# Patch embedding in chunks of 128 features, with four pixel buffers and a new order of loads

**Profile.** The page is one execution under the profiler, slowest core; times in us unless marked ns, Lnnn a source line. Parts: engine busy times, 40 slices in busy tenths (PEclk is TensorE's granted clock), DMA queues, the critical chain, the costliest instruction groups (busy, mean ns, idle before and its releaser), DMA issues.

```text
span 1093.5 us, 29046 instructions
## 1 busy us (share of the span) xinstructions
PE 875.4 (80%) x10136; PEld 782.5 (72%) x10137; DVE 719.3 (66%) x2288; ACT 471.1 (43%) x916; POOL 498.2 (46%) x820
## 2 busy tenths in 40 slices
PE   0678398787869999478898888888883499999994
PEld 0667387677768888467787777877773399999993
DVE  5456666766776666357788887888877265655652
ACT  0114144434443333145555555555553155555552
POOL 4942234333343333724564655546556034344443
PEclk9879655555555555555555555555555599999997
DMA  8546201121110000000010000001002323333332
GB/s 207 147 138 172 83 1 45 43 87 43 43 51 0 0 0 1 1 2 2 11 32 9 13 10 27 14 9 31 11 11 76 95 38 53 52 53 54 51 55 26
DMA packets 29358, 49.13 MB, mean 45 GB/s; under 512 B 5495, under 2 KB 22426, under 8 KB 29282
## 3 DMA queue, kind: packets, MB, share of 16 engines
q1 hardware_dynamic: 16344, 35.05, 11.3%
q0 software_dynamic: 11136, 9.55, 6.3%
q10 hardware_dynamic: 1834, 3.95, 1.4%
HBM read 33.81 MB, written 13.50 MB: 43 GB/s over the span
## 4 chain that ended last, share of the span: by engine, by line
PE 37%; issue 23%; POOL 19%; DVE 10%; DMA 6%; ACT 2%; SPq 1%; POOLq 1%; DVEq 0%; ACTq 0%
PE ps_s L1421 10%; POOL p_lo L594 9%; PE ps_q L1302 6%; PE ps_q L1436 4%; PE ps_o L1436 3%; DMA pixT<-in_pixT 3%; POOL routed L653 3%; PE ps_q L1231 2%; DVE mpad L1067 2%; PE ps_o L1310 2%; PE ps_v L1317 2%; PE ps_a L1346 1%; POOL rstd_s L628 1%; POOL stream L637 1%; DMA w_center<-in_w_center 1%
## 5 line engine op out<-in xcount | busy, mean ns | idle before, releaser
L594 POOL TENSOR_TENSOR p_lo<-probs,p_hi 81x243 f16<-81x243 f32 x256 | 164.7, 674 | 187.3 <-ACT probs L754 186.2
L1302 PE MATMUL ps_q<-aT,w_qk 96*128 96x81 f16 x2304 | 169.4, 271 | 40.5 <-DVE aT L1010 26.3
L1302 PEld LDWEIGHTS ps_q<-aT,w_qk 96*128 96x128 f16 x2304 | 158.2, 145 | 53.1 <-DVE aT L1010 30.4
L1421 PE MATMUL ps_s<-xs,w 97*128 97x256 f16 (+1 forms) x1008 | 120.4, 279 | 6.8 <-DVE xs L1186 4.8
L1361 PE MATMUL ps_q<-values,p_hi 81*81 81x33 f16 x768 | 110.7, 224 | 8.0 <-POOL p_lo L594 4.2
L1421 PEld LDWEIGHTS ps_s<-xs,w 97*128 (+1 forms) x1008 | 99.5, 100 | 23.4 <-issue 8.8
L1361 PEld LDWEIGHTS ps_q<-values,p_hi 81*81 81x81 f16 x768 | 106.0, 174 | 12.9 <-issue 5.5
L1363 PE MATMUL ps_q<-values,p_lo 81*81 81x17 f16 x768 | 108.6, 212 | 0.0
L1363 PEld LDWEIGHTS ps_q<-values,p_lo 81*81 81x81 f16 x768 | 103.6, 175 | 0.0
L1190 DVE TENSOR_TENSOR hs<-h,hs 128x512 f16<-128x512 f32 x84 | 55.4, 685 | 64.2 <-ACT hs L816 64.2
L668 POOL DMA_INDIRECT out<-ys,picked x56 | 87.0, 1553 | 17.7 <-issue 17.1
(11 more groups left out here) (223 smaller groups left out, 2009.8 us busy)
## 6 DMA issues: line engine op xcount, KB each, us to landing
w_whole<-in_e SPq DMA_DIRECT2D x16, 576.0 KB
pix<-in_pix SPq DMA_DIRECT2D x16, 367.5 KB
pixT<-in_pixT SPq DMA_DIRECT2D x16, 367.5 KB, 4.6
picked<-routed SPq DMA_DIRECT2D x28, 194.0 KB, 2.4
w_center<-in_w_center SPq DMA_DIRECT2D x5, 576.0 KB, 11.9
out<-stream SPq DMA_DIRECT2D x4, 486.0 KB
routed<-padding SPq DMA_DIRECT2D x9, 194.0 KB, 5.3
w_qk<-in_qk ACTq DMA_DIRECT2D x2, 576.0 KB
```

The lines of the kernel that those rows point to most:

```text
L594: last = tt(p_lo[:, p, r], probs[:, r], p_hi[:, p, r], ALU.subtract)
L1302: last = pe.matmul(ps_q[:, (a * GROUPS + g) * SEQ:(a * GROUPS + g + 1) * SEQ], w_qk16[:, block, w, c, a, g, :], aT[:, p, x, c, :], start=( ...
L1421: last = pe.matmul(bank[:, m * WIDE:(m + 1) * WIDE], w1[0:k, bass.ds(first + at, 128)], xs[0:k, p, x, c, :], start=(i == 0), stop=(i == le ...
```

**Timings so far.**

| | before |
|---|---|
| time, median of 3 (lowest to highest) | 1095.91 us (1091.46 to 1099.83) |
| the profiled execution's own time | 1095.36 us |
| its span | 1093.5 us |
| busy share PE / DVE / POOL / ACT | 80% / 66% / 46% / 43% |
| chain that ended last: PE / issue / POOL / DVE / DMA | 37% / 23% / 19% / 10% / 6% |
| mean DMA rate over the span | 45 GB/s |

**Computes.**

```python
x5 = jnp.concatenate([x] + _shifts(x), axis=-1)     # x and its 4 one-pixel shifts
tokens = _patchify(x5, 16)                          # (32, 49, 16*16*5*3)
mu = jnp.mean(tokens, axis=-1, keepdims=True)
var = jnp.mean(jnp.square(tokens - mu), axis=-1, keepdims=True)
ln = (tokens - mu) * jax.lax.rsqrt(var + 1e-3) * gamma + beta
h = jnp.einsum('bnf,fd->bnd', ln, W) + b            # d = 192
h = jnp.concatenate([h, txt], axis=1)               # 81 tokens of 192
h = h + attention(layernorm(h))
h = h + attention_and_experts(layernorm(h))
```

**Patch.** The features are cut into chunks of 128 (6 of the center and 2 of the border, the second half empty) in place of 96, so a pair takes 8 chunks in place of 10. There are four buffers each of pix and pixT, and the products alternate over four PSUM banks. The fold is shared out: ACT scales slice 0, POOL slice 3 and the border, DVE adds slices 1, 4 and 2, and matmuls wait for the fold chunk by chunk. The offset row and the column sums are now matmuls over the weights. Factors are worked out for pairs 0-7, 8-13 and 14-15 in place of two halves, results are moved four pairs (then two) at a time, attention weights are loaded behind pair 8, text behind the last pixels, routing tables behind the first expert's weights. POOL splits the second block's attention weights in steps 1 to 3 of the first block.

```diff
+KE = 128
+DEEP = 4
+BATCHES = ((0, 8), (8, 14), (14, 16))
+MOVES = ((0, 4), (4, 8), (8, 12), (12, 14))
+LATE = (14, 16)
...
             for s in ARRIVAL:
                 sp.dma_start(w_center[:, s], t["w_center"][:, s]).then_inc(shift_in[s], 16)
...
-                    sp.wait_ge(pix_used, k - 1)
-                    sp.wait_ge(emb_ps, k - 1)
-                sp.dma_start(pix[:, p, :], t["pix"][k]).then_inc(pix_in[p], 16)
+            for k in range(PAIRS):
+                p = k % DEEP
+                if k >= DEEP:
+                    sp.wait_ge(emb_ps, k - DEEP + 1)
                 sp.dma_start(pixT[:, p, :, :], t["pixT"][k]).then_inc(pixT_in[p], 16)
...
+                if k >= DEEP:
+                    sp.wait_ge(pix_used, k - DEEP + 1)
+                sp.dma_start(pix[0:KC, p, :], t["pix"][k, 0:KC]).then_inc(pix_in[p], 16)
+                sp.dma_start(pix[KC:PAIR, p, :], t["pix"][k, KC:PAIR]).then_inc(pix_in[p], 16)
+                if k == 8:
+                    for b in range(BLOCKS):
+                        sp.dma_start(w_qk[:, b], t["qk"][b]).then_inc(attn_in, 16)
...
+            sp.dma_start(stream[PATCHES:SEQ, :, :], t["txt"]).then_inc(text_in, 16)
+            for first, last in MOVES:
+                move(sp, first, last, 0, emb_moved[0])
+            move(sp, *LATE, 0, moved_late[0])
...
             load_expert(0)
+            for name, tile in (("affine", affine), ("gate", w_gate), ("before", before), ("iota", iota),
+                               ("region", region), ("dest", dest), ("padding", padding), ("jota", jota)):
+                sp.dma_start(tile[:], t[name]).then_inc(route_in, 16)
...
             reciprocal_root(0)
...
             reciprocal_root(1)
+            for i in range(3):
+                weight_low(0, i)
+            reciprocal_root(2)
...
+                if known is not None and 1 <= known <= 3:
+                    weight_low(1, known - 1)
...
+            for c in range(CENTER_CHUNKS):
+                at = shift_chunk(0, c)
+                nc.scalar.activation(w_scaled[:, 0, c], w_center[:, 0, c], ACT.Copy, scale=gain[:, at:at + 1])\
+                    .then_inc(scaled_act, 1)
...
+            add_shift(1, w_scaled[:, 0], w_scaled[:, 0], summed)
+            dve.wait_ge(scaled_pool, 1)
+            add_shift(4, w_scaled[:, 1], w_scaled[:, 1], summed)
+            dve.wait_ge(summed, 2 * CENTER_CHUNKS)
+            nc.vector.tensor_tensor(w_scaled[:, 0], w_scaled[:, 0], w_scaled[:, 1], ALU.add).then_inc(summed, 1)
+            dve.wait_ge(summed, 2 * CENTER_CHUNKS + 1)
+            add_shift(2, w_fold, w_scaled[:, 0], folded)
...
+            for k in range(early + 1, middle):
+                statistics(k)
+                finish(k - early - 1, k - early)
+            factors(slice(*BATCHES[1]))
+            for k in range(middle, PAIRS):
+                statistics(k)
+                finish(k - early - 1, k - early)
+            factors(slice(*BATCHES[2]))
+            finish(PAIRS - early - 1, early)
             dve.wait_ge(rstd_ready, 2)
+            finish(*BATCHES[1])
+            dve.wait_ge(rstd_ready, 3)
+            finish(*BATCHES[2])
...
+            def offset(s, c, first=False):
+                at = shift_chunk(s, c)
+                rows = w_center[:, s, c, :] if s < SHIFTS else w_halo[:, c, :]
+                pe.matmul(ps_v[0:PAIR, DIM:2 * DIM], shift[:, at:at + 1].to_broadcast([KE, PAIR]), rows,
+                          start=first, stop=False)
...
+            for k in range(PAIRS):
+                pe.wait_ge(pixT_in[k % DEEP], 16 * (k // DEEP + 1))
+                if k >= DEEP:
+                    pe.wait_ge(emb_raw, k - DEEP + 1)
                 for c in range(FEATURE_CHUNKS):
+                    if k == 0 and c < CENTER_CHUNKS:
+                        pe.wait_ge(folded, c + 1)
...
+                    last = pe.matmul(embedded(k), pixT[:, k % DEEP, c, :], w_fold[:, c, :],
                                      start=(c == 0), stop=(c == FEATURE_CHUNKS - 1))
```

More of the change, by code:

```diff
@@ L34 @@
 COPIED = SHIFTS * CENTER
-CENTER_CHUNKS = CENTER // KC
-FEATURE_CHUNKS = FEATURES // KC
+KE = 128
+CENTER_CHUNKS = CENTER // KE
+HALO_CHUNKS = -(-HALO // KE)
+FEATURE_CHUNKS = CENTER_CHUNKS + HALO_CHUNKS
+DEEP = 4
 PAIR = 2 * PATCHES
@@ L94, in build @@
         tick = sb("tick", [1, 1])
-        gain = sb("gain", [KC, SHIFTS * CENTER_CHUNKS + 2])
-        shift = sb("shift", [KC, SHIFTS * CENTER_CHUNKS + 2])
+        gain = sb("gain", [KE, SHIFTS * CENTER_CHUNKS + HALO_CHUNKS])
+        shift = sb("shift", [KE, SHIFTS * CENTER_CHUNKS + HALO_CHUNKS])
         b_row = sb("b_row", [1, DIM])
@@ L129, in tmp @@
                 return embedding.enter_context(nc.sbuf_tensor(name, shape, F32))
[L131 to L138, removed]
             w_qk = tmp("w_qk", [KC, BLOCKS, CHUNKS, 2, GROUPS, 128])
@@ L142, in build @@
             w_p = tmp("w_p", [KC + 1, BLOCKS, CHUNKS, DIM])
+            raw = tmp("raw", [PAIR, PAIRS, DIM])
+            pix = tmp("pix", [PAIR, DEEP, FEATURES])
+            pixT = tmp("pixT", [KE, DEEP, FEATURE_CHUNKS, PAIR])
+            w_fold = tmp("w_fold", [KE, FEATURE_CHUNKS, DIM])
+            w_halo = tmp("w_halo", [KE, HALO_CHUNKS, DIM])
+            w_center = tmp("w_center", [KE, SHIFTS, CENTER_CHUNKS, DIM])
+            w_scaled = tmp("w_scaled", [KE, 2, CENTER_CHUNKS, DIM])
         w1 = sb("w1", [KC + 1, EXPERTS * W1_SIZE], F16)
@@ L249, in build @@
         finishing = sem("finishing")
-        pix_in = [sem(f"pix_in{p}") for p in range(2)]
-        pixT_in = [sem(f"pixT_in{p}") for p in range(2)]
+        pix_in = [sem(f"pix_in{p}") for p in range(DEEP)]
+        pixT_in = [sem(f"pixT_in{p}") for p in range(DEEP)]
         pix_used = sem("pix_used")
@@ L255, in build @@
         scaled_pool = sem("scaled_pool")
+        scaled_act = sem("scaled_act")
+        summed = sem("summed")
         folded = sem("folded")
-        offset_step = sem("offset_step")
         sums_ps = sem("sums_ps")
@@ L416, in build, with move @@
         by_tile = stream[0:PATCHES].rearrange("s (k i) d -> s k i d", i=2)
[L418 to L422, removed]
+        def move(eng, first, last, second, moved):
+            eng.wait_ge(emb_done, last)
+            eng.dma_start(by_tile[:, first:last, second, :],
+                          raw[second * PATCHES:(second + 1) * PATCHES, first:last, :]).then_inc(moved, 16)
@@ L424, in _, with shift_chunk, embedded @@
+        def shift_chunk(s, c):
+            return s * CENTER_CHUNKS + c
+        def embedded(k):
+            return (ps_q, ps_a, ps_o, ps_s[:, 0])[k % DEEP][0:PAIR, 0:DIM]
         @block.sync
         def _(sp):
[L426 to L429, removed]
@@ L444, in _ @@
[L444 to L455, removed]
+            for k in range(PAIRS):
+                p = k % DEEP
+                if k >= DEEP:
+                    sp.wait_ge(emb_ps, k - DEEP + 1)
+                sp.dma_start(pixT[:, p, :, :], t["pixT"][k]).then_inc(pixT_in[p], 16)
+                if k >= DEEP:
[5 more added lines that the diff above has]
+                        sp.dma_start(w_qk[:, b], t["qk"][b]).then_inc(attn_in, 16)
+                        sp.dma_start(w_v[:, b], t["v"][b]).then_inc(attn_in, 16)
+                        sp.dma_start(w_p[0:KC, b], t["p"][b, 0:KC]).then_inc(attn_in, 16)
+                        sp.dma_start(w_p[KC:KC + 1, b], t["p"][b, KC:KC + 1]).then_inc(attn_in, 16)
@@ L457, in _ @@
+            sp.dma_start(stream[PATCHES:SEQ, :, :], t["txt"]).then_inc(text_in, 16)
+            for first, last in MOVES:
+                move(sp, first, last, 0, emb_moved[0])
+            move(sp, *LATE, 0, moved_late[0])
             for p in range(2):
-                sp.wait_ge(emb_moved[p], 16 * (PAIRS - MOVE_BEHIND))
-                sp.wait_ge(moved_late[p], 16 * MOVE_BEHIND // 2)
+                sp.wait_ge(emb_moved[p], 16 * len(MOVES))
+                sp.wait_ge(moved_late[p], 16)
@@ L518, in _ @@
             pool.wait_ge(small_in, 48)
[L519 to L525, removed]
+            pool.wait_ge(shift_in[3], 16)
+            nc.gpsimd.tensor_tensor(w_scaled[:, 1], w_center[:, 3],
+                                    gain[:, shift_chunk(3, 0):shift_chunk(4, 0)].unsqueeze(2)
+                                    .to_broadcast([KE, CENTER_CHUNKS, DIM]), ALU.mult).then_inc(scaled_pool, 1)
             pool.wait_ge(halo_in, 16)
@@ L529, in _ @@
             nc.gpsimd.tensor_tensor(w_fold[:, CENTER_CHUNKS:, :], w_halo[:, :, :],
[L530 to L556, removed]
+                                    gain[:, n:n + HALO_CHUNKS].unsqueeze(2).to_broadcast([KE, HALO_CHUNKS, DIM]),
+                                    ALU.mult).then_inc(scaled_pool, 1)
             def reciprocal_root(part):
-                at = slice(part * PAIRS // 2, (part + 1) * PAIRS // 2)
+                at = slice(*BATCHES[part])
                 pool.wait_ge(var_ready, part + 1)
@@ L564, in _, with weight_low @@
             reciprocal_root(0)
```

(207 more changed lines are left out.)

16 lines of the change are left out of this document (3 added, 13 removed).

**Effect.** Run time went down by 3.0%.

| | before | after |
|---|---|---|
| time, median (lowest to highest) | 1095.38 us (1091.46 to 1099.83), 4 runs | 1062.33 us (1061.21 to 1065.77), 4 runs |
| ratio to before | | 0.9702, 95% interval 0.9659 to 0.9746 |
| span of the profiled execution | 1093.5 us | 1060.6 us |
| first embedding product starts | 29.1 us | 16.2 us |
| last embedding product ends | 113.8 us | 71.9 us |

The kernel is 33 us faster (1095.4 - 1062.3). In the two profiled executions all of it lies ahead of the first attention transpose: it starts 33.9 us earlier, and what follows is 1.0 us longer.

What follows compares the result with a forecast made beforehand. A loop of two buffers, not an engine, was taken to bound the embedding. First transpose 29 us earlier, 2 us given back by POOL's splits, the rest unchanged: 1096 - 27 = 1069 us, range 1056 to 1084 us (8 in 10).

Steps and rivals of the forecast that it cites:

- The mechanism: Embedding pair loop: with two buffers transfers and matmuls take turns; with four, loads run ahead and transfers set the pace.
- a faster and a slower group: TensorE's matmuls in the pair loop: 2.6 us a pair by the faster group, 4.1 us by the slower; transfers need 3.5.
- The transfer rate: Embedding loads: 17.3 MB at 219 GB/s take 79 us from about 3 us, last pixels near 82 us, 27 us earlier.
- The tail: From last pixels to first attention transpose: 18.2 us falls to 16 us, with nine tiles left to finish, not ten.
- POOL's second set of weight splits: Now inside the first attention steps: gives back an estimated 2 us of the gain.
- The slower case: Embedding: TensorE or statistics hold buffers, pixels stay at 118 GB/s, 1122 us; chance of slower by over 1% 0.04.

**Why the prediction was right, and which of its sizes were off.**

**The mechanism held in the main.** The prediction said that before the change transfers and matmuls took turns over two buffers, and that with loads running ahead the transfers would set the pace. In the pair loop before, TensorE waited 19.2 us for pixels and the DMA moved 149 GB/s; in the loop after, it waited 5.6 us and the DMA moved 238 GB/s. A pair cost 5.3 us and costs 3.5 us now. The transfers are not alone in setting that pace: the mean busy share of the DMA over the loop was 0.94, TensorE was busy for 50.4 of its 56 us, and from 25 to 40 us TensorE never stopped while the DMA share was 0.75.

The time moved from 1095.4 to 1062.3 us, inside the predicted 1056 to 1084 us and 6.7 us below the 1069 us taken as likeliest. The first product starts 13.0 us earlier (16.2 against 29.1 us), the loop is 28.8 us shorter (84.6 to 55.8 us), and from the last product to the first attention transpose it takes 7.9 us longer (13.4 to 21.4 us): together the 33.9 us by which attention starts earlier. The fold, shared out among three engines, is only part of the earlier start: with chunks of 96 put back alone the first product started at 22.3 us, 6.1 us later.

**Half of the shorter loop is TensorE's own time.** Of the 28.8 us, 13.6 us are fewer waits for pixels; the other 15.2 us are TensorE's busy time (65.4 to 50.2 us), with 16 matmuls a pair in place of 20 and a clock that fell less often, less the matmuls of the offset row and the column sums that TensorE took over. Before the change, behind four waits for pixels of 1.7 to 6.0 us, 20 matmuls took 5.17 to 5.30 us at a granted clock of 0.63 to 0.66, and 3.41 us elsewhere: 7.3 us in all. After it, one group of 16 behind a wait of 4.8 us took 4.52 us at 0.60, and 2.76 us elsewhere. The prediction named a faster and a slower group, but its sum has no term for what fewer waits give back in clock.

**The transfer rate was mis-sized.** The sum took 219 GB/s from a stretch of the kernel before and put the last pixels near 82 us. The mean was 260 GB/s, and the last product started at 69.1 us. The stretch chosen, 15 to 25 us, was not full speed, though the prediction called the queue full: the DMA share was 0.86, the last weights moved at 252 GB/s up to 17 us, and from 19 to 22 us, where the first pixels were only just being issued behind routing tables, the rate was 163 GB/s. After the change the DMA moved 398 GB/s while the weights landed over 128 partitions (262 GB/s with chunks of 96 put back alone) and 256 to 259 GB/s from 40 to 70 us, where it was always busy.

**The tail was mis-sized, and in the other direction.** It was to shrink from 18.2 us to 16 us; from the start of the last product to the first attention transpose it took 24.2 us (16.9 us before, from the same point). With pixels arriving faster, DVE fell behind them. From 64.0 to 85.1 us the chain of waits is nearly all DVE: statistics of the last three pairs, two sets of factors of about 3 us each, one scaled add of 2.95 us (0.37 us otherwise) while POOL split the attention weights, and the finishing of ten pairs. Then a move of 4.93 us stands in the chain, since DVE, before its first attention work, now waits until fourteen of the sixteen pairs have been moved, where it waited for four. The two errors, 13 us too late for the pixels and 8 us too short for the tail, partly cancelled. That the time came out only 6.7 us from the likeliest value is in part luck.

**POOL's second set of weight splits** was estimated to cost 2 us in the first attention steps. A 3.0 us wait is in the chain at 106.7 us; the row calls it issue, and POOL is in a split of 3.09 us there. But from the first transpose to the end the kernel takes 967.3 us against 966.3, in one execution each, while the changed kernel's own runs spread over 4.6 us. So about 1 us shows, and even that is not clear of the spread.

**What was credited to the buffers alone was shared.** The prediction counted on four buffers. With two of them put back, the changed kernel lost only 8.2 us (1070.5 us); with chunks of 96 put back, 7.9 us (1070.2 us); with both, 25 us (1087.4 us, 0.9921 of before). So the main cause of the 33 us is depth and chunk width together, and most of it lies in the pair loop: 25 of 33 us go when both are undone, while either of them alone keeps two thirds of that. In the traces, undoing both makes the loop 19.4 us longer (75.2 against 55.8 us) and starts the first product 5.3 us later (21.5 against 16.2 us).

With two buffers TensorE still waits for pixels: 14.4 us in all with 16 matmuls a pair, which then costs 4.1 us, and 11.1 us with 20, at 4.7 us a pair. With four buffers these waits are 5.6 and 1.3 us, and a pair costs 3.5 and 3.8 us, the latter with TensorE busy for all of the 30 us from 25 to 55 us.

The rest of the change (shared fold, offset row on TensorE, order of loads) gave 7 us alone; its parts were not told apart. Four buffers at chunks of 96 gained 17.9 us without that rest and 17.2 us with it (1087.4 to 1070.2 us). Without it, the attention weights, still issued by ACT at their old place, blocked ACT's queue for 13.7 us and landed at 91 us.

**The slower case did not come.** It supposed that TensorE or the statistics would hold the buffers at 118 GB/s; TensorE needed 2.6 us a pair and was granted a clock of 0.98 on the mean until the last product. The nearest to that case was 25 to 30 us, with 160 GB/s while TensorE never stopped.

**What is not settled.** POOL's split beside DVE's finishing costs a few microseconds, seen in rows; moving it behind POOL's last reciprocal root gained nothing that can be measured (1060.5 us, the interval overlaps), and six other adds then took 6.20 us in place of 2.06. Why 128 partitions load faster than 96 is open. A place that avoids both was not tried, nor was a start of attention after fewer moves.

**What to carry to other kernels.**

Where transfers and matmuls take turns, a deeper buffer and a shorter matmul group can win back the same loss, so the two must not be credited one by one: undo each alone and both together (here 8.2, 7.9 and 25 us). Look at the clock too: a group behind a wait can run slower than the rest. When the loop ahead gets faster, size the tail anew from the last arrival: the engine that was hidden (here DVE, with 21 us of statistics, factors and finishing) becomes the path. With deeper buffers, loads on other queues that stood behind the old gaps get late; this change put them into the same order of issue as the pixels, a step that was not measured by itself.

**What the runs showed of the hardware.**

- While the same weights (five loads of 576 KB) landed, between 3 and 10 us, the DMA moved 201 GB/s in the kernel before, 262 GB/s over 96 partitions with the text and tables moved away, and 398 GB/s over 128 partitions.
- One load's issue can hold an engine's queue: with four buffers given to the kernel before, 13.65 us for 576 KB on ACT's queue while SP's queue held the pixels of four pairs (0.98 us with two buffers), and everything that ACT had to do stood behind it.
- In the changed kernel a DVE add of 98 x 192 with both inputs in SBUF took 2.95 us beside a POOL subtraction of 3.08 us that began 0.35 us ahead of it, and 0.37 us with that subtraction moved away; the six adds beside which it was moved took 6.20 us, and 2.06 us without it. The Trainium skill, "SBUF — State Buffer", section "Who interferes with whom", says that a DVE instruction with two SBUF inputs contends with a GpSimd instruction that reads SBUF, that the ports they share are an exclusive lock, and that the order of issue decides which one blocks. The trace agrees: POOL's instruction began first and ended at 73.83 us, the add at 74.05 us.
- With two buffers and chunks of 96 put back, TensorE ran a group of 20 matmuls behind an 8 us wait for pixels in 6.58 us, where the groups before and behind it took 3.41 us; the granted clock over that group was 0.50 of full speed, the lower of the two levels (1.2 and 2.4 GHz). In the kernel before, groups behind waits of 1.7 to 6.0 us took 5.17 to 5.30 us at 0.63 to 0.66, so they ran partly at that level.
